# Six of eight probability tiles transposed by DMA in every chunk of an attention kernel, where half of the chunks had seven

### Which function is being tuned?

```python
q, k, v = jnp.split(qkv.reshape(B, 3 * C, N), 3, axis=1)        # B = 4, C = 128, N = 4096
attn = jax.nn.softmax(jnp.einsum('bcn,bcm->bnm', q, k) * scale, axis=-1)
out = jnp.einsum('bnm,bcm->bcn', attn, v).reshape(B, C, H, W)
...
```

### Which lines change?

All four chunks of a tile now have 6 tiles transposed by DMA and 2 by TensorE. The per-chunk buffers become slices of four common tensors. The row pitch of the transposed values (`VW`) goes from 130 to 132 elements, which is also the pitch of the float32 accumulator. The scaled attention rows get two buffers instead of one, and ScalarE's wait ahead of writing them is for one tile earlier.

```diff
-DT = (6, 7, 6, 7)
-VW = 130
+DT = 6
+DW = 128 * DT
+VW = 132
...
-        PH = [sb_in(l0, f"probs_split{j}", [128, 2, 128 * d], F16) for j, d in enumerate(DT)]
-        PDT = [sb_in(l0, f"probsT_dma{j}", [128, 2, d, 128], F16) for j, d in enumerate(DT)]
-        PTh = [sb_in(l0, f"probsT_hi{j}", [128, KT - d, 128], F16) for j, d in enumerate(DT)]
-        PTl = [sb_in(l0, f"probsT_lo{j}", [128, KT - d, 128], F16) for j, d in enumerate(DT)]
+        PH = sb_in(l0, "probs_split", [128, CPT, 2, DW], F16)
+        PDT = sb_in(l0, "probsT_dma", [128, CPT, 2, DT, 128], F16)
+        PTh = sb_in(l0, "probsT_hi", [128, CPT, KT - DT, 128], F16)
+        PTl = sb_in(l0, "probsT_lo", [128, CPT, KT - DT, 128], F16)
...
-        ON = sb_in(l0, "attn_rows", [128, 128], F32)
+        ON = sb_in(l0, "attn_rows", [128, 2, 128], F32)
...
-                    po.tensor_tensor(PH[j][:, 1, :], P[:, j, 0:128 * DT[j]], PH[j][:, 0, :], ALU.subtract).then_inc(s["pl"], 1)
+                    po.tensor_tensor(PH[:, j, 1, :], P[:, j, 0:DW], PH[:, j, 0, :], ALU.subtract).then_inc(s["pl"], 1)
...
-                    after(act, "ft", T_ - 2)
-                    act.activation(ON[:, :], ACC[:, par, 0:128], ACT.Copy, scale=RC[:, par, :]).then_inc(s["on"], 1)
+                    after(act, "ft", T_ - 3)
+                    act.activation(ON[:, par, :], ACC[:, par, 0:128], ACT.Copy, scale=RC[:, par, :]).then_inc(s["on"], 1)
...
-                for m in range(DT[j], KT):
-                    at = 128 * (m - DT[j])
-                    last = pe.transpose(PS[:, bank, at:at + 128], P[:, j, 128 * m:128 * m + 128], ident)
+                for m in range(KT - DT):
+                    last = pe.transpose(PS[:, bank, 128 * m:128 * m + 128], P[:, j, DW + 128 * m:DW + 128 * m + 128], ident)
                 last.then_inc(s["T"], 1)
...
-                    m = (n + DT[j]) % KT
+                    m = (n + DT) % KT
```

More of the change, by code:

```diff
@@ L241, in _ @@
                         sp.wait_ge(s["av"], U - 3 + OPEN)
-                        sp.dma_start_transpose(PDT[j][:, :, :, :].rearrange("p e m q -> p (e m) q"),
-                                               PH[j][:, :, :].rearrange("p e k -> p (e k)")).then_inc(s_tr[j], 16)
+                        sp.dma_start_transpose(PDT[:, j, :, :, :].rearrange("p e m q -> p (e m) q"),
+                                               PH[:, j, :, :].rearrange("p e k -> p (e k)")).then_inc(s_tr[j], 16)
                         nb = 1 if b == 0 and t == 0 else b + 2 if t == T_QKV + 1 else B
@@ L415, in unit @@
                     after(act, "av", U - 5)
-                    k = (j + 2) % 4
-                    act.activation(PTh[k][:, :, :].rearrange("p m q -> p (m q)"), PS[:, 4 + j % 2, 0:CH - 128 * DT[k]],
+                    act.activation(PTh[:, (j + 2) % 4, :, :].rearrange("p m q -> p (m q)"), PS[:, 4 + j % 2, 0:CH - DW],
                                    ACT.Copy).then_inc(s["hi"], 1)
@@ L426, in unit @@
                     act.wait_ge(s_tr[j], T_ * 16 + OPEN)
-                    act.activation(PH[j][:, 0, :], P[:, j, 0:128 * DT[j]], ACT.Copy).then_inc(s["ph"], 1)
+                    act.activation(PH[:, j, 0, :], P[:, j, 0:DW], ACT.Copy).then_inc(s["ph"], 1)
                     if j == 3:
@@ L638, in unit @@
                     k = (j + 2) % 4
-                    ve.tensor_tensor(PTl[k][:, :, :].rearrange("p m q -> p (m q)"), PS[:, 4 + j % 2, 0:CH - 128 * DT[k]],
-                                     PTh[k][:, :, :].rearrange("p m q -> p (m q)"), ALU.subtract).then_inc(s["lo"], 1)
+                    ve.tensor_tensor(PTl[:, k, :, :].rearrange("p m q -> p (m q)"), PS[:, 4 + j % 2, 0:CH - DW],
+                                     PTh[:, k, :, :].rearrange("p m q -> p (m q)"), ALU.subtract).then_inc(s["lo"], 1)
                 if late4:
@@ L970, in values @@
                 for n in range(KT):
-                    m = (n + DT[j]) % KT
+                    m = (n + DT) % KT
                     if m == 0:
                         pe.wait_ge(s_tr[j], T_ * 16 + (16 + OPEN))
-                    th, tl = (PTh[j][:, m - DT[j], :], PTl[j][:, m - DT[j], :]) if m >= DT[j] else (PDT[j][:, 0, m, :], PDT[j][:, 1, m, :])
+                    th, tl = (PTh[:, j, m - DT, :], PTl[:, j, m - DT, :]) if m >= DT else (PDT[:, j, 0, m, :], PDT[:, j, 1, m, :])
                     v = 8 * j + m
@@ L1007, in unit @@
                         after(pe, "lo", U - 2)
-                    pe.transpose(PS[:, 4, 0:128], ON[:, :], ident).then_inc(s["ft"], 1)
+                    pe.transpose(PS[:, 4, 0:128], ON[:, par, :], ident).then_inc(s["ft"], 1)
             def group_means(b, bank):
```

### What did one profiled run look like?

How to read it: one execution, slowest core, us unless ns; L and a number is a source line. 1 busy time by engine, 2 the same in 40 slices (tenths; PEclk the granted TensorE clock), 3 DMA queues, 4 the chain that set the end, 5 groups by cost and what they waited for, 6 DMA issues and landing times.

```text
span 2530.6 us, 72492 instructions
## 1 busy us (share of the span) xinstructions
PE 2354.4 (93%) x26509; PEld 1822.7 (72%) x26509; DVE 1773.7 (70%) x3815; ACT 1786.9 (71%) x2963; POOL 1264.1 (50%) x939
## 2 busy tenths in 40 slices
PE   4999999999999999999999999899776999999992
PEld 2677777777777777777777777344445999999992
DVE  6678877778877778877777776122565877778785
ACT  4788888888888888888888887111554766667664
POOL 1566555666555666555666665000115655566550
PEclk9999999999999999999999999899987999999996
DMA  2989988889998889978888888532223433334336
GB/s 79 180 156 163 158 168 155 162 158 162 157 170 152 161 163 158 160 138 151 164 161 162 161 159 155 185 126 85 51 66 120 124 111 121 111 112 125 110 99 266
DMA packets 953747, 361.99 MB, mean 143 GB/s; under 512 B 876960, under 2 KB 936864, under 8 KB 945184
## 3 DMA queue, kind: packets, MB, share of 16 engines
q1 hardware_dynamic: 953504, 358.65, 67.2%
HBM read 98.76 MB, written 41.68 MB: 55 GB/s over the span
## 4 chain that ended last, share of the span: by engine, by line
PE 74%; issue 8%; POOL 8%; DVE 4%; DMA 3%; ACT 1%; SPq 1%; POOLq 0%; DVEq 0%; ACTq 0%
PE psum L937 15%; PE psum L938 15%; PE psum L939 15%; POOL probs_split L326 7%; PE psum L977 7%; PE psum L979 7%; PE psum L978 7%; PE psum L1106 5%; PE psum L963 2%; DMA probsT_dma<-probs_split 1%; PE psum L1079 1%; DMA xt_scratch<-xt_stage 1%; DMA final<-x_scratch 1%; SPq L275 0%; DVE padded_hi L842 0%
## 5 line engine op out<-in xcount | busy, mean ns | idle before, releaser
L326 POOL TENSOR_TENSOR probs_split<-probs,probs_split 128x768 f16<-128x768 f32 (+1 forms) x512 | 903.7, 1765 | 642.3 <-ACT probs_split L427 642.3
L629 DVE TENSOR_REDUCE neg_max<-psum 128x1 f32<-128x1024 f32 x512 | 626.4, 1223 | 310.0 <-PE psum L939 306.5
L424 ACT ACTIVATE probs<-psum,exp_bias 128x1024 f32<-128x1024 f32 x512 | 569.9, 1113 | 214.7 <-DVE exp_bias L631 210.7
L977 PE MATMUL psum<-vT_hi,probsT_dma 128*128 128x129 f16 x3328 | 594.8, 221 | 9.4 <-DMA probsT_dma<-probs_split 9.4
L979 PE MATMUL psum<-vT_hi,probsT_dma 128*128 128x129 f16 x3328 | 594.7, 219 | 0.0
L978 PE MATMUL psum<-vT_lo,probsT_dma 128*128 128x128 f16 x3328 | 594.5, 218 | 0.0
L427 ACT ACTIVATE probs_split<-probs 128x768 f16<-128x768 f32 (+1 forms) x512 | 459.2, 897 | 23.6 <-DMA probsT_dma<-probs_split 1.5
L371 POOL TENSOR_TENSOR interp<-row_hats,col_hats 128x360 f32<-128x360 f32 x384 | 294.4, 795 | 214.4 <-PE psum L1106 209.5
L937 PE MATMUL psum<-k_hi,q_hi 128*128 128x512 f16 x1024 | 389.1, 380 | 6.2 <-DVE vT_lo L743 4.0
L938 PE MATMUL psum<-k_lo,q_hi 128*128 128x512 f16 x1024 | 389.2, 380 | 0.0
L939 PE MATMUL psum<-k_hi,q_lo 128*128 128x512 f16 x1024 | 389.1, 380 | 0.0
(11 more groups left out here) (158 smaller groups left out, 5019.9 us busy)
## 6 DMA issues: line engine op xcount, KB each, us to landing
xt_windows<-xt_scratch SPq DMA_DIRECT2D x192, 320.0 KB
xt_scratch<-zeros_f SPq DMA_DIRECT2D x28, 576.0 KB, 3.9
x_image<-x SPq DMA_DIRECT2D x4, 2048.0 KB, 9.9
probsT_dma<-probs_split SPq DMA_TRANSPOSE x512, 4.0
x_residual<-x SPq DMA_DIRECT2D x128, 64.0 KB, 2.6
x_scratch<-x_out SPq DMA_DIRECT2D x128, 64.0 KB, 2.6
x_rows<-x_scratch SPq DMA_DIRECT2D x32, 256.0 KB, 2.9
xt_scratch<-xt_stage SPq DMA_DIRECT2D x128, 64.0 KB
```

The source lines that it names most:

```text
L326: po.tensor_tensor(PH[j][:, 1, :], P[:, j, 0:128 * DT[j]], PH[j][:, 0, :], ALU.subtract).then_inc(s["pl"], 1)
L424: act.activation(P[:, j, :], sc, ACT.Exp, bias=NB[:, par, j:j + 1]).then_inc(s["exp"], 1)
L629: ve.tensor_reduce(NM[:, par, j:j + 1], sc, AX.X, ALU.max, negate=True).then_inc(s["mx"], 1)
L977: pe.matmul(dst, th, Vh[:, p, v, 0:129], start=n == 0, stop=False)
```

### How long did it take before?

| what | before |
| --- | --- |
| median of 3 runs | 2528.55 us (2526.65 to 2532.45) |
| the profiled execution's own time | 2532.45 us |
| its span | 2530.6 us |
| TensorE matmul (PE) busy | 2354.4 us, 93% |
| VectorE (DVE) busy | 1773.7 us, 70% |
| ScalarE (ACT) busy | 1786.9 us, 71% |
| GpSimd (POOL) busy | 1264.1 us, 50% |
| granted TensorE clock, mean | 0.97 |

### Did it help?

Run time went up by 0.68%.

The changed kernel took 2547.27 us (median of 6 runs, 2543.04 to 2551.28) against 2529.61 us before (now the median of 6 runs): 1.0068 of the time before, 95% interval 1.0055 to 1.0082, or 17.7 us slower (14 to 21). Run once more on another occasion it took 2551.88 us against 2528.14, 1.0101 (1.0085 to 1.0116), 23.7 us slower. The ten times behind its two medians have together a median of 2548.4 us, the fifteen of the kernel before 2528.2: 20.3 us. The profiled execution of the changed kernel that is shown here took 2542.49 us, less than any of those ten, so its profile shows somewhat less cost than the medians.

What follows compares the result with a forecast made beforehand. TensorE was taken to bound the attention, so added issue lengthens it and other engines' savings buy nothing. Sum: 2528.5 + 28 for the transposes - 1 for shorter waits = 2555.5, say 2556 us, range 2546 to 2564.

Steps and rivals of the forecast that it cites:

- TensorE bounds the attention: Attention: TensorE has a matmul in flight for all 400.00 us from 1000 to 1400 us; other engines have slack.
- 256 transposes at 0.11 us, 28 us: Chunks 1 and 3 of each tile: one more float32 TensorE transpose each, 0.11 us of issue, 28 us in all.
- Shorter waits give back at most 5 us, counted as 1: TensorE's waits: smaller DMA returns at most 3.9 us, second attention-row buffer at most 1.1 us; 1 us counted back.
- the final transpose: Final transpose: the second buffer of attention rows can give back at most 1.1 us of waiting there.
- Layer 1 stays: Layer 1, after the attention: its time does not change, so it adds nothing to the sum.
- The rival, a few per cent on each value matmul from the pitch or from DMA traffic: Attention's 12,288 value matmuls: easing pitch or DMA traffic saves 3 ns each, 37 us, for 2519 us; chance of faster 0.04.

### Why was the prediction right, and which term was mis-sized?

The changed kernel is slower because TensorE, which was full, has 256 more float32 transposes to issue, 27 us of work. Shorter waits ahead of the first tile and behind the last, a little in the tiles, and a shorter layer 1 gave part of it back.

**TensorE bounds the attention: right.** It is full at granted clock 1.00 before and after. GpSimd lost 21 us of work in 400 and the DMA share fell from 0.86 to 0.79, and no tile got faster for it.

**256 transposes at 0.11 us, 28 us: right.** This is the main cause of the slowdown. A tile went from 11.40 to 11.61 us with two more transposes, 0.105 us each, and 256 of them make 27 us. With nothing but those 256 transposes added to the old kernel, two tiles took 23.24 us where the changed kernel takes 23.22 and the old one 22.80, the attention ended 27.0 us later, and the median rose by 21.4 us, 2549.5 against 2528.1.

**Shorter waits give back at most 5 us, counted as 1: mis-sized.** The waits behind that bound were read from 200 to 1600 us, and so without the filling of the pipeline. The attention grew by 21.6 and 22.9 us in two profiles of the changed kernel, so 5.4 and 4.1 of the 27 us came back.

- At the first tile: it ended 3.0 and 2.0 us earlier (82.79 and 83.78 against 85.81). From 50 to 120 us TensorE waited 4.2 and 4.1 us for the first DMA transposes, against 5.6, 5.4 and 6.2 us in three profiles before, so about 1.4 us is the wait. The rest goes with the granted clock from 60 to 86 us, 1.00 in both against 0.93, and is not shown to come from the change: with six tiles by DMA and all else as before the wait was as short (4.0 us), the clock was 0.93, and the first tile ended at 84.87; in the unchanged kernel the clock was once 0.88 and the first tile ended at 87.7.
- At the end: the last two tiles took 15.5 us in the three profiles with six tiles by DMA, and 16.4 to 16.9 us in the four with seven, so about 1 us goes with the smaller transfer (0.9 us between the kernel with the transposes alone, 16.4 us, and the one with six tiles by DMA and all else as before, 15.5 us).
- In the tiles between: they grew by 25.9 and 26.3 us, and by 27.1 and 27.2 us in the two kernels that have as many transposes but the old pitch and buffers.
- At the final transpose, where 1.1 us was thought to be in reach of the second buffer, TensorE waited 1.1 us as before.

**Layer 1 stays: right for its work, not for its time.** In the profiles it took 949.1, 948.7 and 950.4 us before, 937.6 and 944.0 us in the changed kernel and 938.6 with the transposes alone. At the turns of its loop over half images TensorE is idle for 3 to 6 us, and behind most of them the granted clock is down at its lower level, 1.2 GHz: behind all six in three profiles before, behind five in three of the four with more transposes ahead. At the first turn it was down after 5.3 us of idle time before; in the changed kernel it stayed at 2.4 GHz after 3.0 us in one execution and was down after 3.1 us in the other. That is as the Trainium skill has it in "TensorE: Matmul & The Clock Gate", section "Part 1: The HAM clock gate": the throttle is the resting state and activity lifts it. The trace agrees in so far as the lower level followed idle time at each of these turns. TensorE starts again 1.6 to 1.8 us after a 16 KB packet of the instruction queue has ended, at each of the six turns in all seven profiles; at the first turn this packet begins 2.2 to 2.7 us after TensorE falls idle in the old program, and within 0.5 us in those with more transposes. For such a wait the Trainium skill's page "Runtime: NRT & Kernel Launch", section "Instruction fetch mechanics", says that a taken branch can force a fetch of the target before the engine goes on; the trace agrees in so far as the wait is put to issue, not to another engine, and ends behind such a packet. That the longer program places its instructions otherwise is likely and was not tested alone.

The first profile of the changed kernel shows this term larger than the medians do: its attention ended 21.6 us later, yet its whole time is only 10 us over the profile before. From the attention of the two profiles, 21.6 and 22.9 us over, and the medians, 17.7 and 23.7 us over, with 20.3 for all runs, layer 1 gives back about 2 us. This is an estimate; with the transposes alone it is 5.6 us by the same reckoning (27.0 and 21.4).

**The rival, a few per cent on each value matmul from the pitch or from DMA traffic: did not happen.** The kernel with six tiles by DMA and the old pitch took 2549.8 us beside 2551.9 for the changed one, and a tile of it is 11.62 us beside 11.61. That is 1 us in all the tiles where the rival asked for 37, and DMA traffic gives none of it, since the transfers of the two are alike, and with the transposes alone, where the transfers are as large as before, a tile is 11.62 us too.

The forecast was 27 us on 2528.5, or 2556 us; the first measurement was 17.7 us over, 2547.3 us, and the second 23.7. The sign and the mechanism held, and the size was over by what the fill, the drain, the tiles and layer 1 gave back. The first median lies near the lower end of the range from 2546 to 2564. That end stood for 10 us from shorter waits, but the waits gave 2 to 3 us, 1.4 at the first tile and about 1 at the end: that the first time still fell inside owes something to luck, as the clock in single executions and layer 1 were not in the sum.

### What carries over to other kernels?

When one engine is full at full clock, price a change by the start-to-start distance of its instructions, not by their records (0.11 us here where the record says 0.27), and multiply; in the steady state of this kernel, what other engines were spared bought nothing. Then look at the fill and the drain of the pipeline apart from the steady state, because there a shorter transfer can be on the path even if no tile in the middle waits for it. Before a gain there is put down to the change, take the same stretch from several executions of the old kernel: here its first tile ended at 85.7, 85.8 and 87.7 us, as the granted clock fell. And give a stage behind the change an uncertainty of its own when it has loop turns with idle time near which the clock falls: here unchanged work moved by 5 to 12 us in profiles.

### What was not expected of the hardware?

Unchanged code took another time for code and work ahead of it: the first turn of the loop left TensorE idle for 5.3, 5.7 and 5.2 us in three profiles of the old program, and for 3.0, 3.1, 3.0 and 2.9 us in four of programs with more transposes. The length of this turn repeats within a program, and so it can pass for an effect of the change. It went with the time at which a 16 KB packet of the instruction queue began, 2.2 to 2.7 us into the idle time in the old program and 0.0 to 0.5 us in the others. A float32 transpose of 128x128 that shows as 0.273 us occupied TensorE for about 0.107 us in a full stream, at granted clock 1.00 (0.21 us for a pair).
